# Gated window attention on one core: row products beside the scores, maxima ahead of VectorE's other work, heads scaled by ScalarE

**Profile.** The page is one execution under the profiler, slowest core; times in us unless marked ns, Lnnn a source line. Parts: engine busy times, 40 slices in busy tenths (PEclk is TensorE's granted clock), DMA queues, the critical chain, the costliest instruction groups (busy, mean ns, idle before and its releaser), DMA issues.

```text
span 1923.3 us, 33899 instructions
## 1 busy us (share of the span) xinstructions
PE 1735.8 (90%) x11139; PEld 1513.9 (79%) x11139; DVE 1151.5 (60%) x3643; ACT 980.5 (51%) x2405; POOL 1022.7 (53%) x1019
## 2 busy tenths in 40 slices
PE   2379998999989998999989999899998999899998
PEld 1268887888878887788878888788887888788887
DVE  7646665566656665556655666556664666555664
ACT  2234553455544564455644555455554556545554
POOL 3436545465546555456555654646554655555551
PEclk8578998999999998999999999999998999999999
DMA  4532442534343443334443344253434344334440
GB/s 170 115 64 61 94 75 50 100 64 88 64 83 72 94 83 58 78 75 85 79 74 69 78 94 75 50 103 64 89 61 72 80 94 83 57 73 80 83 83 23
DMA packets 79678, 150.88 MB, mean 78 GB/s; under 512 B 12688, under 2 KB 28816, under 8 KB 75408
## 3 DMA queue, kind: packets, MB, share of 16 engines
q1 hardware_dynamic: 79504, 148.71, 39.5%
HBM read 18.64 MB, written 4.19 MB: 12 GB/s over the span
## 4 chain that ended last, share of the span: by engine, by line
PE 76%; DVE 11%; issue 7%; ACT 1%; DMA 1%; POOL 0%; SPq 0%; DVEq 0%; POOLq 0%
PE pv_bank L1123 21%; PE ring L1084 12%; PE ring L1031 12%; PE acc L1146 10%; PE score L1107 8%; PE score L1109 7%; DVE junk L862 5%; PE ring L1040 2%; PE ring L1133 2%; PE ring L1021 1%; PE ring L1062 1%; ACT stage L608 1%; DVE x_in L773 0%; DVE x_in L739 0%; DVE row_max L862 0%
## 5 line engine op out<-in xcount | busy, mean ns | idle before, releaser
L862 DVE CUSTOM_DVE_ANT_0 junk<-ring,mask,sink 128x384 bf16<-128x384 f32 (+1 forms) x1024 | 548.6, 544 | 651.3 <-PE ring L1084 643.7
L1123 PEld LDWEIGHTS pv_bank<-v,stage 128*128 128x128 f32 x5120 | 710.6, 196 | 20.2 <-issue 5.0
L1123 PE MATMUL pv_bank<-v,stage 128*128 128x65 f32 x5120 | 707.7, 270 | 0.9 <-DVE o_norm L877 0.8
L529 POOL TENSOR_SCALAR_AFFINE_SELECT stage<-stage 128x512 f32<-128x512 f32 x384 | 244.6, 652 | 626.4 <-ACT stage L608 626.1
L608 ACT ACTIVATE stage<-score 128x512 f32<-128x512 f32 x640 | 353.8, 593 | 294.2 <-PE score L1109 293.9
L1084 PE MATMUL ring<-kT_high,qT_full 128*128 128x384 f32 (+1 forms) x1024 | 392.5, 384 | 96.9 <-DVE row_max L862 74.9
L1084 PEld LDWEIGHTS ring<-kT_high,qT_full 128*128 128x128 f32 x1024 | 199.2, 195 | 184.7 <-DVE row_max L862 149.6
L1107 PE MATMUL score<-qT_full,kT_high 128*128 128x512 f32 x640 | 270.8, 423 | 0.0
L1109 PE MATMUL score<-qT_high,kT_low 68*128 68x512 f32 x640 | 259.9, 406 | 0.0
L662 ACT ACTIVATE oT_hi<-ring 128x256 fp32r<-128x256 f32 x256 | 97.0, 379 | 220.6 <-PE ring L1133 220.4
L641 ACT ACTIVATE qT_high<-ring,ident 4x256 fp32r<-4x256 f32 x512 | 196.4, 452 | 4.1 <-PE ring L1062 0.9
(11 more groups left out here) (114 smaller groups left out, 2623.8 us busy)
## 6 DMA issues: line engine op xcount, KB each, us to landing
qT_high<-qT_full SPq DMA_DIRECT2D x64, 512.0 KB, 4.5
qT_full<-q_first SPq DMA_DIRECT2D x64, 256.0 KB, 4.2
qT_full<-q_first_hi SPq DMA_DIRECT2D x64, 256.0 KB, 5.3
qT_full<-q_second SPq DMA_DIRECT2D x64, 256.0 KB, 4.2
qT_full<-q_second_hi SPq DMA_DIRECT2D x64, 256.0 KB, 5.3
kT_high<-k_first_hi SPq DMA_DIRECT2D x128, 64.0 KB, 3.0
kT_high<-k_second_hi SPq DMA_DIRECT2D x128, 64.0 KB, 2.8
x_res<-in_x SPq DMA_DIRECT2D x11, 512.0 KB, 6.0
```

Source lines behind the costliest of these rows:

```text
L529: nc.gpsimd.affine_select(out=pr, in_=pr, compare_op=ALU.is_ge, fill=0.0, base=0, pattern=[[0, GROUP], [sign, P]], channel_multiplier=-sign) \
L862: nc.vector.tensor_tensor_reduce(junk[:, h % 2, 0:cols], ring[h % 2][:, 0:cols], mask[:, m0:m0 + cols], 1.0, sink[:, col:col + 1], ALU.add ...
L1123: last = nc.tensor.matmul(pv[:, h, :], prob[:, q % 2 * 3 + n, h * P:(h + 1) * P], v[:, slot, k, :], start=(n == 0), stop=(n == len(BLOCKS[ ...
```

**Old kernel.**

| | before |
|---|---|
| median of 3 runs | 1929.8 us (1925.65 to 1934.31) |
| the profiled execution: its time, its span | 1925.06 us, 1923.3 us |
| TensorE busy, matmuls | 1735.8 us, 90% |
| VectorE, ScalarE, GpSimd busy | 1151.5, 980.5, 1022.7 us |
| mean granted TensorE clock | 0.948 of full |
| chain that ended last, by engine | PE 76%, DVE 11%, issue 7%, ACT 1% |
| row products (L1084) | 1024, 392.5 us |
| row maxima (L862) | 1024, 548.6 us |
| weighted values (L1123) | 5120 matmuls, 707.7 us |

**Computes.**

```python
xn = layernorm(x)
q = rope(xn @ Wq + bq) * SCALE            # 32 heads of 64
k = rope(xn @ Wk + bk) * SCALE            # 8 key heads, 4 query heads share one
v = xn @ Wv + bv
scores = where(abs(i - j) <= 128, q @ k.T, -1e9)
probs = softmax(concat([scores, sinks]))[..., :-1]     # one sink logit per head
s = (probs @ v) @ Wo + bo
x_q = fp8(xn / scale)                      # scale from the largest |xn|
g = silu(x_q @ w.T + bias)
return x + s * g
```

**Modification.** Row products change places: the first row product comes after the first score product, and where a slot has no projection in `ring[1]` the second one comes right after the second score product. Where it has one, or in the first slot of a step, the fourth comes at the end of the slot, after the last weighting. VectorE takes three or all four maxima before its side work. The heads are multiplied by the reciprocals in four instructions of ScalarE, one for each head, at the end of its slot, and `rden` has two copies. GpSimd's order of some side work changes, and at the start TensorE waits for parts of the loaded weights where it first uses them.

```diff
--- before.py
+++ after.py
@@ -117,11 +117,6 @@
     return k0, (min(q + 1, TILES - 1) - k0 + 1) * P
 
 
-def heads_of(q):
-
-    return (0, 1, 2, 3) if q == TILES - 1 else (0, 2, 1, 3)
-
-
 def chunk_at(n, k, q):
 
     if (k, q) in ((1, 2), (1, 3)):
@@ -137,6 +132,11 @@
     if (k, q) == (5, 2):
         return ("x", n + 1, 1) if n + 1 < BATCH else None
     return None
+
+
+def heads_at(it, q):
+
+    return (0, 2, 1, 3) if q == 0 or chunk_at(it // KV, it % KV, q) is not None else (0, 1, 2, 3)
 
 
 def gated_window_attention(nc, x, w_all, b_q, b_k, b_v, w_o, b_o, sinks, w_ffn, w_scale, b_ffn, rope_cos, rope_sin,
@@ -214,7 +214,7 @@
         stage = sb("stage", [P, 2 * CHUNK], F32)
         prob = stage[:, 0:NP * GROUP * P].rearrange("p (s n) -> p s n", s=NP)
         den = sb("den", [P, GROUP], F32)
-        rden = sb("rden", [P, GROUP], F32)
+        rden = sb("rden", [P, 2, GROUP], F32)
         o_norm = sb("o_norm", [P, GROUP, D], F32)
         oT_hi = sb("oT_hi", [P, 2, KT * P], F32R)
         oT_lo = sb("oT_lo", [P, 2, KT * P], F32R)
@@ -540,22 +540,22 @@
                         rstd_of((it + 2) * TILES + q + 2)
                     if (k, q) == (1, 2) and 0 <= n < BATCH - 1:
                         rstd_of(n + BATCH)
-                    if (k, q) == (6, 3) and new_keys:
-                        keys_low(quad)
                     if real(it):
                         cut(it, q)
                     if q == 1 and real(a):
                         turn_even(a)
                         turn_odd(a)
-                    if q == 2 and real(a):
-                        turn_rest(a)
-                        first_low(a)
                     if (k, q) in ((2, 0), (6, 2)) and new_keys:
                         keys_sum(quad)
                     if (k, q) == (2, 0) and new_keys:
                         keys_low(quad)
+                    if q == 2 and real(a):
+                        first_low(a)
+                        turn_rest(a)
                     if q == 3 and real(a):
                         second_low(a)
+                    if (k, q) == (6, 3) and new_keys:
+                        keys_low(quad)
                     if k == 0 and n >= 1 and q in (1, 3):
                         finish(n - 1, q // 2)
 
@@ -656,6 +656,15 @@
                 upto(act, s_max_turned_pe, 2 * s + pair - 1)
                 nc.scalar.activation(neg_parts[:, pair, :, :], row_max[:, pair, :, :], ACT.Copy, scale=-1.0) \
                     .then_inc(s_neg_done, 1)
+
+            def o_scaled(c, q):
+
+                i = TILES * c + q
+                act.wait_ge(s_norm_self, 2 * i + 2)
+                upto(act, s_oT_pe, i)
+                for h in range(GROUP):
+                    last = nc.scalar.activation(o_norm[:, h, :], pv[:, h, 0:D], ACT.Copy, scale=rden[:, q % 2, h:h + 1])
+                last.then_inc(s_norm_done, 1)
 
             def o_high(c, q):
                 act.wait_ge(s_oT_pe, TILES * c + q + 1)
@@ -708,6 +717,8 @@
                         negated(it, 1)
                     if q == 2 and real(b):
                         negated(b, 0)
+                    if real(back(it, q, 1)[0]):
+                        o_scaled(*back(it, q, 1))
 
             chunk_high(0)
             chunk_high(1)
@@ -850,9 +861,9 @@
                 nc.vector.tensor_tensor(v[:, last, t, 0:D], ring[1][:, (KV - 1) * D:], v_bias[:, (KV - 1) * D:],
                                         ALU.add).then_inc(s_v_done, 1)
 
-            def maximum(b, q, h):
-
-                dve.wait_ge(s_max_pe, TILES * GROUP * b + GROUP * q + heads_of(q).index(h) + 1)
+            def maximum(b, q, h, order):
+
+                dve.wait_ge(s_max_pe, TILES * GROUP * b + GROUP * q + order.index(h) + 1)
                 if q % 2 == 0 and h == 0:
                     upto(dve, s_neg_done, 2 * b + q // 2 - 2 + 1)
                 k0, cols = window(q)
@@ -871,12 +882,8 @@
                 nc.vector.tensor_tensor(den[:, :], pv[:, :, D], sink_exp[:, c % 2, q, :], ALU.add) \
                     .then_inc(s_norm_self, 1)
                 dve.wait_ge(s_norm_self, 2 * i + 1)
-                nc.vector.reciprocal(rden[:, :], den[:, :]).then_inc(s_norm_self, 1)
-                dve.wait_ge(s_norm_self, 2 * i + 2)
-                upto(dve, s_oT_pe, i)
-                nc.vector.tensor_tensor(o_norm[:, :, :], pv[:, :, 0:D],
-                                        rden[:, :].rearrange("p (h a) -> p h a", a=1).broadcast_to([P, GROUP, D]),
-                                        ALU.mult).then_inc(s_norm_done, 1)
+                upto(dve, s_norm_done, i - 1)
+                nc.vector.reciprocal(rden[:, q % 2, :], den[:, :]).then_inc(s_norm_self, 1)
 
             def o_low(c, q):
                 dve.wait_ge(s_oT_hi_done, TILES * c + q + 1)
@@ -950,8 +957,9 @@
                     fill = (it + 2) * TILES + q
                     other = chunk_at(n, k, q)
                     r, tile = back(it + 1, q, 1)
+                    order = heads_at(it, q)
                     if real(r):
-                        maximum(r, tile, 0)
+                        maximum(r, tile, 0, order)
                     if other is not None:
                         if other[0] == "k":
                             keys_turn(other[1], other[2])
@@ -960,12 +968,16 @@
                         elif other[0] == "x":
                             x_low(other[1], 0)
                             x_low(other[1], 1)
+                    if real(r):
+                        maximum(r, tile, order[1], order)
+                        maximum(r, tile, order[2], order)
+                        if order[1] == 1:
+                            maximum(r, tile, 3, order)
                     beside(it, n, k, q)
-                    for h in heads_of(tile)[1:]:
-                        if real(r):
-                            maximum(r, tile, h)
                     if real(back(it, q, 2)[0]):
                         o_low(*back(it, q, 2))
+                    if real(r) and order[1] == 2:
+                        maximum(r, tile, 3, order)
                     if real(back(it, q, 1)[0]):
                         normalised(*back(it, q, 1))
                     if it < 0 and fill + 2 < BATCH:
@@ -1014,6 +1026,8 @@
             def ffn(n, j):
 
                 pe.wait_ge(s_xqT_done, n * KT + KT)
+                if n == 0:
+                    pe.wait_ge(s_w_lo_done, FFN_CHUNK + 1)
                 for t in range(2):
                     tile = 2 * j + t
                     for k in range(KT):
@@ -1052,7 +1066,7 @@
                     if a == 1:
                         pe.wait_ge(s_odd_done, 1)
                     if a == 2:
-                        pe.wait_ge(s_w_lo_done, N_CHUNKS)
+                        pe.wait_ge(s_w_lo_done, W_CHUNKS)
                 project(W_Q + (a % KV * 2 + odd) * P, s_q_pe)
 
             def turn_max(s, pair):
@@ -1063,7 +1077,7 @@
                                             start=True, stop=True)
                 last.then_inc(s_max_turned_pe, 1)
 
-            def score_rows(b, q, h, it, slot):
+            def score_rows(b, q, h, it, slot, order):
 
                 if q == 0 and h == 0:
                     pe.wait_ge(s_qT_first_in, Q_IN * (b + 1))
@@ -1076,10 +1090,12 @@
                     elif other is not None:
                         ring1_read(other)
                 done = TILES * GROUP * b + GROUP * q
-                if h < 2:
-                    upto(pe, s_max_done, done - (0 if h == 1 else 1 if q == 0 else 2))
+                if h == 0:
+                    upto(pe, s_max_done, done - GROUP + heads_at(*back(it, slot, 1)).index(2) + 1)
+                elif h == 1:
+                    upto(pe, s_max_done, done)
                 else:
-                    pe.wait_ge(s_max_done, done + heads_of(q).index(h - 2) + 1)
+                    pe.wait_ge(s_max_done, done + order.index(h - 2) + 1)
                 k0, cols = window(q)
                 nc.tensor.matmul(ring[h % 2][:, 0:cols], qT_full[:, b % 2, h, q * P:(q + 1) * P],
                                  kT_high[:, b % 3, k0 * P:k0 * P + cols], start=True, stop=True).then_inc(s_max_pe, 1)
@@ -1137,6 +1153,8 @@
             def out_project(c, q):
 
                 fresh = c % KV == 0 and q % 2 == 0
+                if c == 0 and q == 0:
+                    pe.wait_ge(s_w_lo_done, N_CHUNKS)
                 if fresh:
                     upto(pe, s_fin_read, (c // KV - 1) * 2 + q // 2 + 1)
                 pe.wait_ge(s_oT_lo_done, TILES * c + q + 1)
@@ -1191,7 +1209,7 @@
 
                     def row(h):
                         if real(r):
-                            score_rows(r, tile, h, it, q)
+                            score_rows(r, tile, h, it, q, heads_at(it, q))
 
                     def weighed(h):
                         if real(c1[0]):
@@ -1220,14 +1238,6 @@
                             if (k, q) in ((1, 0), (1, 2)) and n < BATCH:
```

(58 more changed lines are left out.)

**Effect.** Change in run time: -2.9%.

The changed kernel takes 1874.58 us (median of 4 runs, 1868.0 to 1880.8), the kernel before 1932.05 us beside it. The ratio is 0.9707, 95% interval 0.9664 to 0.9751: faster by 57 us. The profiled execution took 1868.0 us, its span is 1866.3 us against 1923.3 us.

What follows compares the result with a forecast made beforehand. The prediction took TensorE to bound the kernel and summed 1930 - 55 (waits) - 23 (cheaper row products) + 22 (normalisation on ScalarE) = 1874 us, range 1840 to 1912.

Steps and rivals of the forecast that it cites:

- TensorE bounds the kernel where the change acts: TensorE busy 94% from 160 to 1840 us; everything the change touches lies in its loop's 256 slots, 7.0 us each.
- Of 74.9 us of waits for row maxima and 27.7 us ahead of the transposed maxima, 55 us go: TensorE's waits before row products and before transposes of maxima: some 55 of 103 us go with the maxima ahead.
- The 27.7 us were put down to late maxima: Seven TensorE waits before the transposes of the maxima, which need all maxima of two tiles; earlier maxima should shorten them.
- 23 us from cheaper row products: About one of four row products per slot moves behind a score product, saving TensorE 256 x 0.09 = 23 us.
- The 0.09 us: Saving per moved row product on TensorE: 0.17 us behind a score product, 0.26 us between weightings.
- 22 us against it for the multiplication on ScalarE: Heads done about 0.45 us later, delaying next weighting, turned heads and exponentials; 22 us taken off the gain.
- most plain slots (those without a projection ahead of the first weighting) have that much slack and heavy ones do not: Most plain slots were said to have slack of about the heads' 0.45 us delay; heavy slots not.
- The prediction's way to slower: Chain of reciprocals, multiplications, exponentials closes around every slot: 0.5 us each, 128 us against 78, so 1980 us; slower's chance 0.09.
- 78 us: Gain forecast on TensorE before the price of the new normalisation: 55 us of waits and 23 us of cheaper row products.

**Why the prediction was right in its time and wrong in most of its terms.**

1874 us was forecast and 1874.58 us measured. That is luck: the errors cancel. In the runs, the parts are worth, as a share of the kernel before: new places of row products and maxima 5.2% alone (101 us), GpSimd's order 2.1% alone (41 us) and as much on top of the rest, the multiplication on ScalarE minus 5.0% (97 us) on top of the other two. Those two together, without it, took 1780.8 us against 1935.2 us. The main cause of the gain is that TensorE no longer waits for row maxima, in the open (74.9 to 11.9 us ahead of row products) or hidden in its busy time; the change kept 57 us of some 154 us.

- **TensorE bounds the kernel where the change acts: right.** Every part that moved TensorE's waits moved the time.
- **Of 74.9 us of waits for row maxima and 27.7 us ahead of the transposed maxima, 55 us go: direction right, size and half of the cause wrong.** The waits for maxima ahead of row products fell by 63 us when only the places of row products and maxima changed (74.9 to 11.9 us), and hidden waits behind the turned heads, about 0.2 us in most slots and some 35 us in all, went with them. These lay under the modelled ends of the transposes, inside busy time. The prediction read only the open waits of the matmuls; the weight loads' waits for maxima, 149.6 us in 300 places, would have shown that there was more.
- **The 27.7 us were put down to late maxima: wrong.** They were 28.2 us when only row products and maxima changed place, and gone when only GpSimd's order did. The maxima had been ready for 5.3 us (984.35 to 989.69) while their negation stood behind copies of keys in ScalarE's queue, which waited for GpSimd's sum. By the Trainium skill, PSUM — Partial Sum Buffer, section Engine vs sequencer instructions, the queues of ScalarE, VectorE and GpSimd are strictly first in, first out. The trace agrees: a 0.19 us negation whose input was ready waited behind a 4.65 us wait of other work. The prediction did not look at this part of the diff at all.
- **The granted clock had no term.** Behind each 3.95 us wait TensorE ran at 1.2 GHz for a while: 0.58 of full over the 7 us from 990 us on. The Trainium skill, TensorE: Matmul & The Clock Gate, section Terms, puts the penalty at about the throttled time times one less the ratio, half of it for the lower of the two levels here. By that rule these 7 us lost 2.9 us, an estimate; the trace agrees in direction, as the slot with that wait is 5.2 us shorter (12.3 to 7.2 us) where the wait of 3.95 us is gone, 1.2 us more than the wait. The mean clock was 0.935 to 0.948 in the profiles of the three kernels that have the seven waits and 0.956 to 0.972 in the five that don't. Fewer waits for row maxima alone did not raise it: 0.942 with only the places changed. Among those without the seven waits it is lowest with the four multiplications, 0.956 against 0.972 with VectorE's one; why is open.
- **23 us from cheaper row products: right in kind, too large.** Their busy time fell by 12.5 us with the places alone (392.5 to 380.0 us), 0.05 us a slot. The 0.09 us were read from one pair of rows and taken for every slot.
- **22 us against it for the multiplication on ScalarE: the mechanism was right, the size off by a factor of four.** The chain was named, reciprocals, four multiplications, next weighting, and 0.45 us more for it. The step that failed is that most plain slots (those without a projection ahead of the first weighting) have that much slack and heavy ones do not. It is nearly the reverse: the first weighting came later than with VectorE's multiplication in 79 of 110 plain slots, by 0.4 to 0.6 us in most of them (0.89 us behind the row product before it instead of 0.37 us in one of them), and in 9 of 135 heavy ones. That is 40 us; 10 us came ahead of the turned heads and some 31 us in stretches at the lower clock. The prediction's way to slower, 0.5 us in every slot and 128 us in all, is nearer in size to the measured 97 us than its 22 us, but it too was wrong about where: a third of the slots paid. The time stayed below that of the kernel before because the rest of the change was worth 154 us and not 78 us.
- **Length, not blocking.** One instruction for all four heads (three of them not scaled by their own reciprocal) took 1802.4 us, ScalarE waiting and doing nothing 1793.9 us, VectorE multiplying 1780.8 us. By ratios, 71 of the 97 us go with the step from one instruction to four, the clock's part included (0.970 and 0.956). The Trainium skill, ScalarE: Activation LUTs, section What ACT_TABLE_LOAD costs, gives 186 ns and 0.833 ns an element, 93 ns more for each pointer operand, and about 93 ns of overlap back to back. The estimate from it for four of 64 elements is 1.05 us and for one of 256 elements 0.49 us. The trace has 0.93 and 0.47 us and agrees roughly: the four pay a fixed cost each.

**What to carry to other kernels.**

When work is pulled off the queue of a busy engine, ask what the bounding engine waits for next: here the next weighting waits for the normalised heads, and half a microsecond more in them delayed it in about a third of the slots, mostly by as much. Turning one instruction of 0.42 us on VectorE into four short ones on ScalarE, which had half its time free, cost 97 us, since they stand on that chain. Look at the waits of weight loads too: they were the rows that held the hidden waits for maxima. And read a diff part by part: a few moved lines in a side engine's order were worth 41 us, through another engine's queue and the clock.

**What the runs showed of the hardware that was not expected.**

- A wait of TensorE can lie inside its busy time: two 128x128 transposes show 0.39 us, the next matmul can start 0.22 us behind the first, and up to 0.2 us of waiting between leaves no wait of a matmul. The wait shows at the weight load: 149.6 us for row maxima there, 74.9 us at the matmuls.
- A wait of 3.95 us was followed by a granted clock of 0.58 over 7 us, so that its price was more than its length: that slot of step 6 shrank by 5.2 us (12.3 to 7.2 us, from the end of one projection to the end of the next) with the wait of 3.95 us gone.
- ScalarE's instruction on 128x64 took 314 ns on average, on 128x256 474 ns: four times the elements for 1.5 times the time.
